# Rounding to whole numbers without a clip, in the third layer of a four-layer kernel

### Which function is being tuned?

```python
def _act_quant(x):
    scale = 127.0 / jnp.clip(jnp.max(jnp.abs(x), axis=-1, keepdims=True), 1e-05)
    return jnp.clip(jnp.round(x * scale), -128, 127) / scale

def _bitlinear(x, w, nw, b=None):
    xn = x * jax.lax.rsqrt(jnp.mean(jnp.square(x), axis=-1, keepdims=True) + 1e-08) * nw
    xq = xn + jax.lax.stop_gradient(_act_quant(xn) - xn)
    wq = w + jax.lax.stop_gradient(_weight_quant(w) - w)
    y = xq @ wq.T
    return y if b is None else y + b

def _hgrn_mlp(x, wg, ng, wd, nd):
    y = _bitlinear(x, wg, ng)
    gate, y = jnp.split(y, 2, axis=-1)
    return _bitlinear(jax.nn.silu(gate) * y, wd, nd)

# in the third layer's forward:
    i = _bitlinear(mx, wi, ni)
    f = jax.nn.sigmoid(_bitlinear(mx, wf, nf))
    i = jax.nn.silu(i) * (1 - f)
    o = _hgrn_scan(i, f)
    g = _bitlinear(mx, wg, ng)
    o = _rmsnorm(o, gn, 1e-05) * jax.nn.silu(g)
    x = x + g_msa[:, None, :] * _bitlinear(o, wo, no_)
    mlp_in = _layernorm(x) * (1 + sc_mlp[:, None, :]) + s_mlp[:, None, :]
    x = x + g_mlp[:, None, :] * _hgrn_mlp(mlp_in, wm1, nm1, wm2, nm2)
```

### What does the change do?

`rounded` loses its clip to the range -128 to 127, and so does `hidden_whole` for even tiles. Odd tiles of the hidden rows, which took three passes (multiply and minimum, maximum, add and subtract), take two: multiply and add, then subtract. For the first three matrices each tensor of half 0 is scaled just before it is rounded, where the three were scaled ahead of all rounding.

```diff
@@ rounded @@
                 name, half = WHOLE[k]
                 o = u3[:, half, PLACE[name]]
-                after(mark(ts(o, o, 127.0, -128.0, ALU.min, ALU.max)))
                 ts(qi[:, PLACE[name], 4 * half:4 * half + 4, :], o, MAGIC, MAGIC, ALU.add, ALU.subtract
                    ).then_inc(S("whole"), 1)
@@ first three matrices @@
             dve.wait_ge(S("l2_scale"), 2)
             for k in (0, 2, 4):
                 name, half = WHOLE[k]
-                m = tt(u3[:, half, PLACE[name]], u3[:, half, PLACE[name]], by_tile(qs[:, half, PLACE[name], :]))
-            after(mark(m))
-            for k in range(6):
-                if k % 2:
-                    dve.wait_ge(S("h2_scaled"), k // 2 + 1)
+                scaled = mark(tt(u3[:, half, PLACE[name]], u3[:, half, PLACE[name]],
+                                 by_tile(qs[:, half, PLACE[name], :])))
+                after(scaled)
                 rounded(k)
+                dve.wait_ge(S("h2_scaled"), k // 2 + 1)
+                rounded(k + 1)
@@ hidden_whole @@
                 o = hidn[:, t, :]
-                if t % 2 == 0:
+                if t % 2:
+                    dve.wait_ge(S("l2_scale"), 7 + t // 4)
+                    after(mark(ts(o, o, qs[:, t // 4, 1, t % 4:t % 4 + 1], MAGIC, ALU.mult, ALU.add)))
+                else:
                     dve.wait_ge(S("m2_scaled"), t // 2 + 1)
-                    after(mark(ts(o, o, 127.0, -128.0, ALU.min, ALU.max)))
-                else:
-                    dve.wait_ge(S("l2_scale"), 7 + t // 4)
-                    after(mark(ts(o, o, qs[:, t // 4, 1, t % 4:t % 4 + 1], 127.0, ALU.mult, ALU.min)))
-                    after(mark(ts(o, o, -128.0, None, ALU.max)))
                 if t >= 2:
                     dve.wait_ge(S("m2_hqT"), t - 1)
-                ts(hq[:, t % 2, :], o, MAGIC, MAGIC, ALU.add, ALU.subtract).then_inc(S("m2_hq"), 1)
+                if t % 2:
+                    m = ts(hq[:, t % 2, :], o, MAGIC, None, ALU.subtract)
+                else:
+                    m = ts(hq[:, t % 2, :], o, MAGIC, MAGIC, ALU.add, ALU.subtract)
+                m.then_inc(S("m2_hq"), 1)
```

### What does the profiler show before the change?

How to read it: one execution, slowest core, us unless ns; L and a number is a source line. 1 busy time by engine, 2 the same in 40 slices (tenths; PEclk the granted TensorE clock), 3 DMA queues, 4 the chain that set the end, 5 groups by cost and what they waited for, 6 DMA issues and landing times.

```text
span 516.7 us, 7343 instructions
## 1 busy us (share of the span) xinstructions
PE 392.2 (76%) x2488; PEld 253.2 (49%) x2489; DVE 332.2 (64%) x815; ACT 272.5 (53%) x748; POOL 136.4 (26%) x162
## 2 busy tenths in 40 slices
PE   4989999989999979669898889889971521246564
PEld 4656567557567655445465445445541411104343
DVE  4447888646777843795847656512299189789784
ACT  1475554698697534365474452554424840475342
POOL 1043343433455620102306310001012032280101
PEclk9999999999999998988759858996995555555597
DMA  8950000000000000000000000000000000000001
GB/s 313 437 202 1 1 1 1 1 2 2 0 2 1 1 2 1 0 1 1 1 0 1 2 1 1 1 1 1 1 0 0 1 1 0 1 1 0 1 0 41
DMA packets 3836, 13.26 MB, mean 26 GB/s; under 512 B 372, under 2 KB 2420, under 8 KB 3284
## 3 DMA queue, kind: packets, MB, share of 16 engines
q1 hardware_dynamic: 3800, 12.80, 6.2%
HBM read 12.28 MB, written 0.52 MB: 25 GB/s over the span
## 4 chain that ended last, share of the span: by engine, by line
PE 58%; DVE 24%; ACT 7%; issue 7%; POOL 2%; DMA 1%; POOLq 0%; SPq 0%; ACTq 0%; DVEq 0%
PE bank L955 7%; PE bank L935 6%; PE bank L982 6%; PE bank L969 6%; PE bank L940 3%; DVE area L1428 3%; PE bank L1053 3%; PE bank L1001 3%; DVE tab_ L1428 3%; DVE area L1431 3%; PE bank L1208 2%; PE bank L1187 2%; DVE nmax L1575 2%; PE bank L1106 2%; PE bank L1282 2%
## 5 line engine op out<-in xcount | busy, mean ns | idle before, releaser
L532 ACT ACTIVATE big<-bank 128x512 f32<-128x512 f32 (+1 forms) x104 | 53.2, 532 | 64.7 <-PE bank L1192 44.2
L532 ACT ACTIVATE area<-bank 128x512 f32<-128x512 f32 (+3 forms) x68 | 37.2, 552 | 53.4 <-PE bank L940 16.4
L1575 DVE TENSOR_REDUCE nmax<-bank 128x2 f32<-128x512 f32 x64 | 42.4, 681 | 32.1 <-PE bank L1165 31.9
L456 POOL TENSOR_TENSOR big<-big,rrec 128x512 f32<-128x512 f32 x44 | 44.9, 1041 | 67.8 <-DVE rrec L1630 67.7
L1614 DVE TENSOR_REDUCE nmax<-bank 128x2 f32<-128x512 f32 x64 | 43.4, 680 | 29.3 <-PE bank L955 29.2
L1622 DVE COPY area<-bank 128x512 f32<-128x512 f32 x64 | 42.6, 684 | 9.4 <-PE bank L969 8.6
L532 ACT ACTIVATE big<-bank,nmax 128x256 f32<-128x256 f32 x88 | 41.1, 479 | 12.1 <-PE bank L935 8.1
L935 PE MATMUL bank<-xT,w0s 128*128 128x256 f32 x128 | 33.9, 396 | 5.5 <-issue 5.4
L955 PE MATMUL bank<-area 64*128 64x256 f32 x256 | 36.3, 402 | 0.0
L982 PE MATMUL bank<-area 128*64 128x256 f32 x256 | 34.7, 391 | 0.6 <-ACT big L532 0.6
L1297 PE MATMUL bank<-identb,area 128*128 128x128 bf16 x40 | 6.0, 309 | 38.1 <-DVE area L1431 38.0
(11 more groups left out here) (237 smaller groups left out, 885.5 us busy)
## 6 DMA issues: line engine op xcount, KB each, us to landing
w2s<-w SPq DMA_DIRECT2D x1, 4352.0 KB, 26.2
rows<-row SPq DMA_DIRECT2D x1, 1600.0 KB, 10.9
w0s<-w SPq DMA_DIRECT2D x3, 512.0 KB, 6.8
w1s<-w SPq DMA_DIRECT2D x1, 1408.0 KB, 15.7
w0s<-w SPq DMA_DIRECT2D x1, 1024.0 KB, 12.9
xs<-x SPq DMA_DIRECT2D x1, 512.0 KB, 4.1
out<-tab_ SPq DMA_DIRECT2D x2, 256.0 KB, 2.3
tabs<-tab SPq DMA_DIRECT2D x1, 423.5 KB, 5.1
```

The source lines that it names most:

```text
L456: pool.tensor_tensor(prob[n % SLOTS], prob[n % SLOTS], rrec0[:, n % 4, :].unsqueeze(2).to_broadcast([P, QT, SEQ]), ALU.mult).then_inc(S("a ...
L532: return nc.scalar.activation(o, i, f, **kw)
L1575: V.tensor_reduce(nmax[:, c % 2, :, h % 8], ring_bank("S", n, 0)[:, :].rearrange("p (q k) -> p q k", q=QT), AX, ALU.max, negate=True).then ...
```

### How fast was the old version?

| what | value |
|---|---|
| median of 3 runs | 516.98 us (511.12 to 519.7) |
| profiled execution: its own time, its span | 518.54 us, 516.7 us |
| granted TensorE clock, mean over the span | 0.837 of full speed |
| busy: TensorE matmul | 392.2 us (76%) |
| busy: VectorE | 332.2 us (64%) |
| busy: ScalarE | 272.5 us (53%) |
| busy: GpSimd | 136.4 us (26%) |
| `tensor_scalar` on VectorE (L1431) from 370 us on | 48 instructions, 19.6 us |

### Faster or slower?

Faster: a run takes 0.98% less time than it did.

| what | before | after |
|---|---|---|
| median of 20 runs | 516.66 us (511.12 to 519.7) | 510.5 us (505.13 to 515.2) |
| ratio | | 0.9902, 95% interval 0.9875 to 0.9928 |
| profiled execution: its own time, its span | 518.54 us, 516.7 us | 511.04 us, 509.2 us |
| granted TensorE clock, mean | 0.837 | 0.848 |

A forecast was written before the change was run, and what follows sets the result against it. Where the change acts, the kernel was taken as latency-bound, short serial steps mostly on VectorE. Gains of 0.2 + 1.8 + 2.4 = 4.4 us gave 516.98 - 4.4 = 512.6 us, between 508.0 and 516.5 us.

The forecast's parts named there:

- First three matrices: ScalarE's scaling of odd tensors gates the next step; VectorE's earlier end may save the gap between two copies, 0.2 us.
- Output projection and MLP input: VectorE runs without a pause; four clips with hand-over, about 0.46 us each on the path, make 1.8 us.
- Hidden rows: Eight VectorE passes of about 0.44 us go, 3.5 us, but VectorE reaches the residual only about 2.4 us earlier.
- The ring through ScalarE: In the hidden rows, scaling waits behind an earlier even row's copy; about 2.4 us per two rows, setting the tail's pace.
- Everything behind is serial: After the changed parts all work is serial, so the summed gain of 4.4 us should reach the end.
- The feared case: ScalarE's ring takes all gain in the hidden rows' tail and runs fall high: 519 us; chance of slower 0.02.

### Why was the prediction right?

The prediction was 512.6 us, in 508.0 to 516.5, from a gain of 4.4 us; the measured median is 510.5 us, and the ratio of 0.9902 makes the gain 5.1 us (3.7 to 6.5). The main cause of the outcome is that passes of about 0.46 us each were taken out of VectorE's chain where VectorE hands over last: the four stretches of the third layer that the change touches are shorter by 4.94 us, and with the hidden rows put back as they were, 2.78 us of that were gone, with the ten clips put back 1.84 us. The granted TensorE clock was 0.50 in these stretches before and after, so the clock has no part in it. The forecast of 512.6 us is 2.1 us above the measured median: 0.5 us is gain in the four stretches that it did not count, 0.3 us is the median before, which was 516.98 us when it was made, and the rest lies outside the stretches, in the spread of whole executions, of which it had no count.

- First three matrices, forecast 0.2 us, measured 0.34 us. The forecast said that ScalarE, busy with its own scaling of the odd tensors, gates the step, so that six clips fewer on VectorE bring nothing but the gap between two ScalarE copies. With the clips put back and the new order kept the stretch stayed at 4.59 us. So six clips were indeed worth nothing, and the gap between the copies closes by the new order alone, where the forecast had put it to VectorE's earlier end.
- Output projection and MLP input, forecast 1.8 us, measured 0.92 + 0.91 us. VectorE runs there without a pause, and each of four clips was worth its busy time and its hand-over, 0.46 us.
- Hidden rows, forecast 2.4 us, measured 2.77 us. The mechanism held: eight passes went, which at 0.46 us each would be 3.7 us, and VectorE's waits for ScalarE rose from 0.67 to 1.51 us and took back nearly all of the rest. With one ScalarE instruction moved, so that tile 6 is scaled ahead of two copies, the wait before it vanished and the stretch lost another 1.15 us. The ring through ScalarE (an even tile is rounded, turned and copied before the next but one is scaled) was forecast at 2.4 us for two tiles, and the scalings of tiles 2, 4 and 6 start 2.38 and 2.59 us apart, where they stood 3.30 and 3.05 us apart before. The size was 0.4 us too small; this is the term that was mis-sized. The ring was taken to set the pace of the whole tail, but it held VectorE for 0.20 us at tile 4 and 1.31 us at tile 6 and nowhere else. The forecast counted its 2.4 us row by row without showing the count, so which row was too long stays open. Putting the third pass of the odd tiles back cost 1.39 us, so three of those four passes counted in full.
- Everything behind is serial, the forecast said, so that the gain reaches the end. The trace bears that out: from the MLP's residual on, over the next 9 us, every VectorE instruction is 6.33 to 6.34 us earlier than in the kernel before: the 4.94 us, and 1.40 us that it had ahead of the first changed instruction.
- The feared case, in which ScalarE takes all of the tail's gain, did not come: it took 0.8 us in waits.

What the runs do not settle is the difference outside these stretches. The two profiles are 7.5 us apart, 2.6 us of it where the program is the same: 1.40 us ahead of the third layer's rounding and 1.16 us behind the MLP's residual. Of the 1.16 us, 0.92 us lies in four matmuls of the last layer, which took 3.50 us at a granted clock of 0.51 before and 2.58 us at 0.71 after. That last part of the span is long wherever these four are slow, with the change's passes in place or not: 39.99 and 40.00 us where they took 2.58, 40.93 where 3.27, 41.15 and 41.16 where 3.50, and 42.06 where 3.62. Whether the change makes their clock rise sooner, or chance does, six traces do not tell. Over 20 runs the gain is 5.1 us, which agrees with the 4.94 us of the stretches within its interval. That they come so near is in part luck: eight of the 20 runs before lie between 511.1 and 513.8 us and the other twelve between 515.1 and 519.7, so a median there depends on how many fall in either group.

### What carries over to other kernels?

A pass taken from a busy engine is worth its start-to-start time where that engine hands over last, and nothing where another engine ends later: eighteen passes went here, and the gain is that of ten, with 0.34 us from a new order. Before counting them, look at what each hand-over waits for, and at what it will wait for next; here moving one instruction of the engine that became the wait took another 1.15 us off its stretch. A gain of 1% is smaller than what two executions of one kernel differ by, so cut the traces at instructions that both kernels have and compare stretch by stretch: unedited stretches repeated to 0.02 us while whole times moved by several us.

### What did the runs show of the hardware?

The same four matmuls of the last layer took different times at the same point of the program. First the kernel before, then the kernel after, each with the timeline of TensorE and then the busy time by stretches (stretch, length, busy time and count of TensorE's matmuls, its weight loads, VectorE, ScalarE and GpSimd, then the granted clock, DMA share, GB/s):

```profile
485.32 3.50 PE L1375 MATMUL bank<-xT,w3s 128*128 128x512 f32 x4
```

```profile
485.30:488.66 3.36, 3.36 (x6) 1.32 (x5) 1.66 (x3) 1.71 (x3) 0.00 (x0) 0.51 0.00 0
488.66:492.10 3.44, 3.44 (x17) 2.94 (x16) 2.50 (x11) 3.20 (x7) 0.00 (x0) 1.00 0.00 0
```

```profile
478.99 2.58 PE L1375 MATMUL bank<-xT,w3s 128*128 128x512 f32 x4
```

```profile
479.00:481.40 2.40, 2.40 (x5) 0.92 (x5) 0.95 (x2) 1.67 (x3) 0.00 (x0) 0.71 0.00 0
```

Before, TensorE was busy without a pause and went through all four at a granted clock of 0.51, the lower of its two levels (1.2 of 2.4 GHz), and had the full clock right behind them; after, the clock rose within them (0.71 on average) and they took 0.92 us less. In the four variants of the changed kernel that were run they took 3.62, 2.58, 3.50 and 3.27 us. By the Trainium skill ("TensorE: Matmul & The Clock Gate", Part 1: The HAM clock gate) the number of matmuls that run at the lower rate varies from run to run of one kernel. These six traces are of six kernels that have the same program here, and their times of 2.58 to 3.62 us agree with it.

A `tensor_scalar` of VectorE on 128x4 elements took 1.19 us beside one of 0.17 us. In the kernel before, timeline of all engines:

```profile
459.27 2.48 POOL L524 TENSOR_TENSOR area<-big,rows 128x512 f32<-128x512 f32 x2
...
460.59 1.19 DVE L1431 TENSOR_SCALAR area<-area 128x4 f32<-128x4 f32 x1
...
468.54 0.17 DVE L1431 TENSOR_SCALAR area<-area 128x4 f32<-128x4 f32 x1
```

The long one ends at 461.78, with GpSimd's products at 461.75; the short one meets no work of GpSimd. The rounding of hidden tile 0 likewise took 1.12 us after the change, beside a GpSimd product, where others took 0.43. By the Trainium skill ("SBUF — State Buffer", Who interferes with whom) VectorE and GpSimd share a pair of ports, and when VectorE works in a mode that uses both pairs, which `tensor_scalar` can enter, whoever issues first holds the shared pair for its whole instruction while the other is blocked. The rows agree, but they do not show the mode, and no run here took GpSimd's product away. It stands in both kernels and cost the comparison nothing.
